# A relative-position bias kept in DRAM four times, and slab reads that take the copies in turn

### What is the reference?

```python
def _L0_xattn_ref(query, key, value, Wq, bq, Wk, bk, Wv, bv, rel_emb):
    q, k, v = ...                                  # projections, 16 heads of width 16
    scores = jnp.einsum('bhqd,bhkd->bhqk', q, k) / jnp.sqrt(jnp.float32(dk))
    rel_idx = jnp.arange(Lq)[:, None] - jnp.arange(Lk)[None, :] + MAX_LEN - 1
    bias = rel_emb[:, rel_idx]                     # rel_emb: 16 x 249
    attn = jax.nn.softmax(scores + bias[None], axis=-1)
    return jnp.einsum('bhqk,bhkd->bhqd', attn, v)
...
x = x + jnp.tanh(g_xattn[0]) * _L0_xattn_ref(_layernorm(x), ctx_1024, ctx_1024, ...)
```

### What does the change do?

The two DRAM tensors have four rows, one for each copy of all 16 heads' bias rows; a row is 17664 elements apart from the next. The store writes every 128-element piece four times, by a source that is broadcast. A slab read takes partition p from copy p mod 4, at the same place within the copy as before, so that SBUF gets the same numbers in the same places. Neither the issue order nor anything else differs.

```diff
+COPIES = 4
+APART = H * EXT + EXT + 256
...
                     for dst, dram in ((slabh, k.exth_dram), (slabl, k.extl_dram)):
-                        row = dram.ap()[d:d + 1, :]
-                        sp.dma_start(dst[:, d % NSLAB, 0:SLAB_USED], bass.AP(dram, row.offset, [[1, P], [1, SLAB_USED]]))\
+                        groups = P // COPIES
+                        sp.dma_start(dst[:, d % NSLAB, 0:SLAB_USED],
+                                     bass.AP(dram, d * EXT, [[COPIES, groups], [APART + 1, COPIES], [1, SLAB_USED]]))\
                             .then_inc(slab_in[d % NSLAB], 16)
...
-                    wide = lambda t: t.ap().rearrange("h (b n) -> (h b) n", n=P)
-                    act.dma_start(wide(k.exth_dram), exth[:, :].bitcast(F32)).then_inc(ext_stored, 16)
-                    act.dma_start(wide(k.extl_dram), extl[:, :]).then_inc(ext_stored, 16)
+                    for dram, part in ((k.exth_dram, exth[:, :].bitcast(F32)), (k.extl_dram, extl[:, :])):
+                        act.dma_start(bass.AP(dram, 0, [[P, P], [APART, COPIES], [1, P]]),
+                                      part.unsqueeze(1).to_broadcast([P, COPIES, P])).then_inc(ext_stored, 16)
...
-        k.exth_dram = nc.dram_tensor("bias_high", (H, EXT), F32, kind="Internal")
-        k.extl_dram = nc.dram_tensor("bias_low", (H, EXT), FP16, kind="Internal")
+        k.exth_dram = nc.dram_tensor("bias_high", (COPIES, APART), F32, kind="Internal")
+        k.extl_dram = nc.dram_tensor("bias_low", (COPIES, APART), FP16, kind="Internal")
```

### What does the profiler show before the change?

The page is one execution under the profiler, slowest core; times in us unless marked ns, Lnnn a source line. Parts: engine busy times, 40 slices in busy tenths (PEclk is TensorE's granted clock), DMA queues, the critical chain, the costliest instruction groups (busy, mean ns, idle before and its releaser), DMA issues. The chain is left out here.

```text
span 292.3 us, 5488 instructions; the slowest of 8 cores (281.7 to 292.3 us)
## 1 busy us (share of the span) xinstructions
PE 256.6 (88%) x2014; PEld 163.6 (56%) x2014; DVE 208.2 (71%) x436; ACT 161.7 (55%) x322; POOL 152.3 (52%) x196
## 2 busy tenths in 40 slices
PE   8798993899999999999696898769999978989995
PEld 3353641556666665567585543225666656638684
DVE  4368673257788899988995627899999959574123
ACT  3386772246665666455699173247777757343510
POOL 5755353135899888508566373158888865100000
PEclk9999997579999999999999999999999969999999
DMA  6699989506666631012300154330000000410001
GB/s 135 188 142 175 266 153 193 190 3 207 85 212 130 167 108 41 2 54 74 91 0 0 43 166 116 108 108 4 4 1 3 3 1 3 166 71 0 0 2 36
DMA packets 18037, 25.22 MB, mean 86 GB/s; under 512 B 1846, under 2 KB 13146, under 8 KB 17882
## 3 DMA queue, kind: packets, MB, share of 16 engines
q1 hardware_dynamic: 17722, 24.77, 34.0%
q10 hardware_dynamic: 288, 0.10, 0.1%
HBM read 20.12 MB, written 4.69 MB: 85 GB/s over the span
## 5 line engine op out<-in xcount | busy, mean ns | idle before, releaser
L805 ACT ACTIVATE prob<-a_sb 128x512 f32<-128x512 f32 x128 | 74.4, 596 | 53.5 <-PE a_sb L625 34.4
L1100 POOL TENSOR_TENSOR remn<-prob 128x512 f16<-128x512 f32 x57 | 65.2, 1155 | 35.1 <-ACT prob L805 34.6
L911 DVE CUSTOM_DVE_ANT_0 a_mb<-a_mb,a_slabh 128x512 f32<-128x512 f32 x64 | 42.8, 715 | 26.5 <-issue 26.5
L618 PE MATMUL a_sb<-qs,ks 98*128 98x512 bf16 x128 | 50.9, 398 | 7.3 <-DMA qs<-a_negT 6.6
L935 DVE TENSOR_TENSOR remn<-prob 128x512 f16<-128x512 f32 x49 | 50.1, 1047 | 3.1 <-ACT prob L805 3.1
L601 PE MATMUL a_mb<-ks,qs 96*128 96x512 bf16 x128 | 38.8, 389 | 5.1 <-DVE a_mx L916 4.7
L916 DVE TENSOR_REDUCE a_mx<-a_mb 128x2 f32<-128x1024 f32 x32 | 37.6, 1208 | 1.9 <-PE a_mb L601 1.9
L653 PE MATMUL a_ob<-v,prob 128*128 128x49 bf16 x424 | 36.4, 187 | 2.1 <-DVE remn L935 2.0
L653 PEld LDWEIGHTS a_ob<-v,prob 128*128 128x128 bf16 x424 | 30.8, 99 | 10.1 <-DVE remn L935 4.0
L623 PE MATMUL a_sb<-a_slabh,anti 128*128 128x256 f32 (+1 forms) x64 | 36.3, 567 | 0.0
L655 PE MATMUL a_ob<-v,remn 128*128 128x33 bf16 x424 | 35.0, 180 | 0.0
(11 more groups left out here) (244 smaller groups left out, 473.1 us busy)
## 6 DMA issues: line engine op xcount, KB each, us to landing
a_slabh<-bias_high SPq DMA_DIRECT2D x16, 320.0 KB, 7.5
a_slabl<-bias_low SPq DMA_DIRECT2D x16, 160.0 KB, 8.2
a_work<-in_L_ffn_W SPq DMA_DIRECT2D x8, 256.0 KB, 6.1
wt<-in_L_w SPq DMA_DIRECT2D x7, 256.0 KB, 6.4
key_stacks<-part SPq DMA_DIRECT2D x3, 384.0 KB, 3.1
qs<-query_stacks SPq DMA_DIRECT2D x2, 576.0 KB, 6.7
ks<-key_stacks SPq DMA_DIRECT2D x2, 576.0 KB, 7.6
qs<-in_L_ffn_w SPq DMA_DIRECT2D x1, 1024.0 KB
```

What stands on the lines that cost most here:

```text
L618: mm = pe.matmul(sbank[n % 2][:, :], k.ks[0:KALL, d, kt * P:kt * P + P], k.qs[0:KALL, d, :], start=True, stop=True)
L805: act.activation(prob[:, d % 2, kt, :], sbank[n % 2][:, :], ACT.Exp).then_inc(exp_done, 1)
L911: ins = dve.tensor_tensor_reduce(out=mbank[step % 2][:, m, :], in0=mbank[step % 2][:, m, :], in1=back, scale=1.0, scalar=LOWEST, op0=ALU.a ...
L1100: pool.tensor_tensor(remn[:, c % 2, kt, :], prob[:, c % 2, kt, :], high[:, c % 2, kt, 1::2], ALU.subtract).then_inc(lo_pool, 1)
```

### What were the times without the change?

| | us |
|---|---|
| median of 3 runs | 290.92 |
| the three runs | 290.52, 290.92, 294.08 |
| the profiled execution, own time | 294.11 |
| its span on the slowest core (core 0) | 292.3 |
| spans of cores 0 to 7 | 292.3, 286.6, 281.7, 286.5, 282.8, 285.8, 287.8, 289.8 |
| PE, DVE, ACT, POOL busy on core 0 | 256.6, 208.2, 161.7, 152.3 |

### Did it help?

Change in run time: -2.6%.

The kernel with four copies takes 284.28 us (median of 6 runs) against 292.08 us for the kernel before in the same comparison (290.92 us in the three runs ahead of the prediction). The ratio is 0.9738 with a 95% interval of 0.9683 to 0.9794: faster by 2.6%. In some executions of most kernels here a few cores are granted a lower clock, or the time is over 1.5% above the shortest; the ratios leave these executions out, the medians do not. The profiled execution took 284.23 us; its cores span 279.4 to 282.4 us, where they spanned 281.7 to 292.3 us before.

The account below looks back on a forecast made before the run. It took the sync engine's one queue of transfers, not TensorE, to bound the kernel where the change acts. 4 us of wait and 3 us of clock back, less 2 us for another core: 290.9 - 5 = 285.9 us, range 280.5 to 291.5.

Parts of the forecast that it names:

- The main cause: Slab reads: all 128 partitions read windows four bytes apart of one 3 KB stretch, a conflict that four copies would spread.
- The rate: Twelve slab reads, 2.88 MB: from 160 to 250 GB/s, 6.5 us less, 4.5 us net of the store.
- What makes the wait: Sync engine's one queue: rows of negated maxima stand behind slab reads, and scores wait for them; 5.8 us on core 0.
- The wait and the clock: Slowest core: 4 us of TensorE's wait for rows of maxima and 3 us of lowered clock given back.
- The other cores: 2 us taken off the gain, for another core that becomes the slowest.
- The store: Store writes 384 KB instead of 96 KB; 2 us more, slab reads starting near 14.7 instead of 12.65 us.
- The other side: Slab reads slow per piece; longer store delays first maxima by 3 us: 294 us, or 297.5; slower by over 2% 0.05.

### Why was the prediction right, and which of its steps were off?

The prediction was 285.9 us with a range of 280.5 to 291.5, and 284.28 us was measured. It gave "within 2%" 0.55 and "faster by over 2%" 0.40; the time fell just into the latter, at 2.6%.

**The main cause.** With all 128 partitions reading windows 4 bytes apart in one 3 KB stretch of DRAM, the transfer engines were busy at low rates, a 4 KB row of negated maxima landed late, TensorE waited for it and its granted clock fell. Reading from four places takes this away. That the addresses do it is shown by two kernels that differ from the changed one in nothing else (the bias values that arrive are others, the work and the transfers are the same): with all reads in one stretch the time was 0.9% above the kernel before, with the reads over four places 4 KB apart 1.6% below it, and with four true copies 2.6% below it. The number of copies, their store and the pattern of the read gain nothing by themselves: with four copies stored and one read the kernel took 293.15 us, 1.0% more than before. What the profiles show of each, in means over the cores:

| kernel | GB/s, 14 to 20 us | GB/s, 38 to 44 us | low part of the seventh slab, us from issue to landing | time by that of the kernel before |
|---|---|---|---|---|
| before: one copy, one stretch | 107 | 176 | 9.6 | 1 |
| four copies stored, one read | 151 | 136 | 11.1 | 1.0104 |
| the changed pattern, one stretch | 130 | 115 | 10.9 | 1.0088 |
| four places 4 KB apart | 166 | 212 | 6.3 | 0.984 |
| two copies | 162 | 216 | 6.3 | not comparable |
| four copies (the change) | 200 | 216 | 6.2 | 0.9738 |

The seventh slab, which is read beside the first rows of maxima and just ahead of the stacks, separates the kernels in which every core waits for such a row (9.6 to 11.1 us) from those in which at most two cores do (6.2 to 6.3 us). The rate of the first reads doesn't: it was 151 GB/s in a kernel with the wait and 162 in one without.

**The rate, named rightly, sized too high.** The prediction said that the first twelve slab reads go from 160 to 250 GB/s and end 4.5 us earlier, net of the store. In the mean of the cores their last landed at 33.2 us before and 28.3 us after, 4.9 us earlier. Over the whole of these reads that is 140 and 190 GB/s (2.88 MB in 20.6 and 15.1 us), so both rates were put too high, and the time between them came out nearly right. From 14 to 20 us the mean went from 107 to 200 GB/s. That the rate had room was read correctly from 91 GB/s of busy engines beside 349 GB/s with other traffic.

**What makes the wait: the step that failed.** The prediction said that the kernel is bound by the sync engine's one queue, in which the rows of maxima stand behind the slabs. With these rows on a queue of their own and all reads in one stretch, a row issued at 31.10 us was used at 41.30 us, TensorE waited 6.45 us for it, and the time was 297.52 us or more. In the kernel before, with one queue, a first row was used 9.2 us after its issue. So standing behind the slabs in one queue is not what made the rows late; they were late where the transfer engines were busy at low rates, in either queue. The Trainium skill's page "DMA: Bandwidth & Descriptors" says in its section "Issuing engines are not separate DMA queues" that transfers of any issuing engine run on the same 16 engines and interleave; the 10.2 us on a queue of its own agree with that.

**The wait and the clock.** The prediction gave the slowest core 4 us of wait and 3 us of clock back. In the profiles core 0, the slowest, lost its wait of 5.8 us, its granted clock from 45 to 60 us went from 0.60 to 1.00, and its span went from 292.3 to 282.4 us, 9.9 us less; 4.1 us of that are left for the clock and all else. So both terms were right in kind and together 2.9 us too small for this core. The low clock goes with the wait: with four copies stored and one read, the cores that waited 2.2 to 4.5 us around 50 us had 0.66 to 0.77 from 45 to 60 us, and with the change, where none waited over 0.3 us for a row, all had 1.00.

**The other cores.** The prediction took 2 us off, because another core would become the slowest. That did not happen in the profiles: core 0 stays the slowest (282.4 us), and the profiled executions differ by 9.9 us as well (294.11 and 284.23 us). The deduction came near the measured gain all the same, which is luck: the profiled execution before was 2.0 us above the median of 292.08 us, so the medians differ by only 7.8 us. All cores had the wait, 1.5 to 5.8 us at its longest, and all but a rest of 0.3 us on one core is gone; they now end within 3.0 us of each other (279.4 to 282.4), where they ended within 10.6 us. The mean span fell by only 5.5 us (286.7 to 281.2). The time is that of the slowest core, so taking away a wait that strikes the cores differently is worth more than its mean.

**The sum.** The gain was put at 5 us and was 7.8 us (292.08 to 284.28). Of these 2.8 us, 1.2 don't show in the forecast, as it started from 290.92 us and the kernel before took 292.08 us in the comparison; so 285.9 us lies only 1.6 us from 284.28.

**The store.** The prediction put 2 us on it. The high part lands after 6.8 us instead of 6.5 on core 0, and the first slab read is issued at 13.17 us instead of 12.54 in the mean of the cores: 0.6 us. But where no read profits, the kernel with the fourfold store is 3.0 us (1.04%) slower than the one before, more than this delay; how that arises was not isolated.

**The other side.** The way in which the time could have grown, reads that are slow per piece and not through the shared stretch, at 294 us, did not happen. What it takes for the cause, the piece by itself, is excluded by the two kernels that differ in addresses alone: the pieces are the same, and the time is 0.9% above or 1.6% below that of the kernel before.

### What carries over to other kernels?

When a transfer's engines are busy and the rate is a quarter of what the same engines move at another time (91 and 349 GB/s here), look at the addresses: reads by many partitions that overlap in a few KB of DRAM were slow here, and four places 4 KB or 69 KB apart gave the rate back, for the price of a longer store. Two places took the waits away too, but their time was not comparable. Judge it by the stretch in which the backlog reaches the critical engine (here the seventh slab, read beside the 4 KB rows that the scores wait for), and by the slowest core; in the profiles, once nothing waited, more rate was worth nothing. When a transfer's access pattern is rewritten, keep its outermost count at a multiple of the 16 engines (32 and 128 here): with an outermost count of 4, a quarter of the engines did the work and the kernel took 322.2 us.

### What did the runs show of the hardware?

A single transfer engine moved 25 GB/s (four engines, 99 GB/s) when the reads were spread over few engines and four copies, and 5.7 GB/s (16 engines, 91 GB/s from 16 to 18 us on one core) when 16 engines read one 3 KB stretch. If the outermost count sets the split, as the share suggests, each of the four engines read one copy alone, windows that overlap as much as before, at 25 GB/s. Overlap within one engine's own reads would then cost nothing, and the loss would come from many engines on one stretch at once; this is inferred from one run and was not tried by itself.

How much one stretch costs differs between the cores. With four copies stored and one read, one core of each of the pairs 0 and 1, 2 and 3, 4 and 5, 6 and 7 moved 175 to 219 GB/s from 14 to 20 us, the other 96 to 115; with the changed pattern in one stretch it was 155 to 177 and 76 to 105, again one core of each pair. With four places 4 KB apart no core was below 155. So something between the two cores of a pair may have a part in the slowness; no run here had one core of a pair alone.

The distance that relieves is small: 4 KB and 2 KB gave 284.48 us, 69 KB and 34.5 KB 284.28 us, in two comparisons. The Trainium skill's page "DMA: Bandwidth & Descriptors" tells in "Latency and other measured facts" of a related loss, for rows whose pitch is a large power of two, restored by a padding of 4 KiB, and calls channel aliasing an inference. The pitch of 4 bytes here is another case, and no run here shows which part of the memory is shared.

The number of engines follows the outermost count of the access pattern: with 32 or 128 the engines' share reached 1.02 to 1.15 in single windows of core 0, and 4 gave 0.26. The Trainium skill's page "DMA: Bandwidth & Descriptors", in "Why a DMA increments its semaphore by 16 and not by 1", says that the largest number up to 16 that divides the slowest dimension of both patterns is used (4 here, from 4 in DRAM and 128 in SBUF); the share of 0.26 agrees.
